# Recurrent read-out made token by token, its product then turned by TensorE

## The diff under test

The read-out's first two products (`read`) had the weights stationary and the queries moving, and gave the result with features on the partitions and tokens along the columns. They are now made with the queries stationary (64 columns of the array for each sequence, two halves) and the weights moving, and give tokens on the partitions. VectorE multiplies the gated result as before, but the product has to be turned before it can be the stationary operand of `output`. A new entry `turn_z` on PE transposes it (two 128x128 transposes into bank 1 of `spare`), and a new entry `z_keep` on ScalarE copies it to SBUF. `turn_z` stands before the third `x2` in PE's list. `z_keep` stands between the eviction `a2` of lot 1 and the eviction `output` in ScalarE's list. `output` on PE now waits for `z_keep`.

```
 PE_ORDER = (
 ...
-    ("x2t", 1, 1, 2), ("gram2", 1, 1, 1), ("x2", 1, 1, 2, 0), ("output", 1, 2, 1), ("poly2", 1, 1, 0),
+    ("x2t", 1, 1, 2), ("gram2", 1, 1, 1), ("turn_z", 1, 2, 1), ("x2", 1, 1, 2, 0), ("output", 1, 2, 1), ("poly2", 1, 1, 0),
 ...
-    ("x2t", 0, 0, 2), ("gram2", 0, 0, 1), ("x2", 0, 0, 2, 0), ("output", 0, 1, 1), ("poly2", 0, 0, 0),
+    ("x2t", 0, 0, 2), ("gram2", 0, 0, 1), ("turn_z", 0, 1, 1), ("x2", 0, 0, 2, 0), ("output", 0, 1, 1), ("poly2", 0, 0, 0),
 ...
 ACT_ORDER = (
 ...
-    ("x2", 1, 1, 1, 1), ("a2", 1, 1, 0), ("x2t", 1, 1, 2), ("a2", 1, 1, 1), ("output", 1, 2, 1), ("a2", 1, 1, 2),
+    ("x2", 1, 1, 1, 1), ("a2", 1, 1, 0), ("x2t", 1, 1, 2), ("a2", 1, 1, 1), ("z_keep", 1, 2, 1), ("output", 1, 2, 1), ("a2", 1, 1, 2),
 ...
-    ("a2", 0, 0, 1), ("output", 0, 1, 1), ("a2", 0, 0, 2), ("o_square", 0, 1), ("b2", 0, 0, 0), ("o_keep", 1, 2, 1),
+    ("a2", 0, 0, 1), ("z_keep", 0, 1, 1), ("output", 0, 1, 1), ("a2", 0, 0, 2), ("o_square", 0, 1), ("b2", 0, 0, 0), ("o_keep", 1, 2, 1),
 ...
-        zs, zg, zT = (sb(n, [P, 2, Q * CH]) for n in ("zs", "zg", "zT"))
+        zs, zg = (sb(n, [P, 2, D]) for n in ("zs", "zg"))
+        zT = sb("zT", [P, 2, H, P])
 ...
                 dst = spare_bank(b, ztd[x].sem, ztd[x].at(it, 2))
                 for m in (W0, W2):
-                    for i in range(Q):
-                        mm = pe.matmul(dst[:, (m * Q + i) * CH:(m * Q + i + 1) * CH], Wn[:, m, x, i, :],
-                                       qT[:, x, i % 2, i // 2, :], start=True, stop=True)
+                    for h in range(H):
+                        for b2 in range(2):
+                            mm = pe.matmul(dst[CH * b2:CH * b2 + CH, m * D + h * HD:m * D + (h + 1) * HD],
+                                           qT[:, x, h, b2, :], Wn[:, m, x, 2 * b2 + h, :], start=True, stop=True)
                 mm.then_inc(zp[x].sem, 1)
 
+            def turn_z(x, it, b):
+                pe.wait_ge(ztd[x].sem, ztd[x].at(it, 2))
+                dst = spare_bank(b, zrd[x].sem, zrd[x].at(it, 1))
+                for h in range(H):
+                    mm = pe.transpose(dst[:, h * P:(h + 1) * P], zg[:, x, h * HD:(h + 1) * HD], identf[:, :])
+                mm.then_inc(zrp[x].sem, 1)
+
             def output(x, it, b):
-                pe.wait_ge(ztd[x].sem, ztd[x].at(it, 2))
+                pe.wait_ge(zrd[x].sem, zrd[x].at(it, 1))
                 pe.wait_ge(wnd[x].sem, wnd[x].at(it, W1 + 1))
                 dst = spare_bank(b, obd[x].sem, obd[x].at(it, 1))
                 for i in range(Q):
                     b2, h = i // 2, i % 2
                     mm = pe.matmul(dst[CH * b2:CH * b2 + CH, h * HD:(h + 1) * HD],
-                                   zT[:, x, i * CH:(i + 1) * CH], Wn[:, W1, x, i, :], start=True, stop=True)
+                                   zT[:, x, h, CH * b2:CH * b2 + CH], Wn[:, W1, x, i, :], start=True, stop=True)
                 mm.then_inc(op[x].sem, 1)
 ...
+            def z_keep(x, it, b):
+                act.wait_ge(zrp[x].sem, zrp[x].at(it, 1))
+                if it:
+                    act.wait_ge(op[x].sem, op[x].at(it - 1, 1))
+                copy(zT[:, x, :, :].rearrange("p h t -> p (h t)"), spare[:, b, 0:D], zrd[x])
 ...
             def read(x, it, b):
                 v.wait_ge(zsd[x].sem, zsd[x].at(it, 1))
-                v.tensor_tensor(zg[:, x, :], spare[:, b, 0:Q * CH], zs[:, x, :], ALU.mult).then_inc(ztd[x].sem, 1)
+                if it:
+                    v.wait_ge(zrp[x].sem, zrp[x].at(it - 1, 1))
+                v.tensor_tensor(zg[:, x, :], spare[:, b, 0:D], zs[:, x, :], ALU.mult).then_inc(ztd[x].sem, 1)
                 v.wait_ge(ztd[x].sem, ztd[x].at(it, 1))
-                v.tensor_tensor(zT[:, x, :], spare[:, b, Q * CH:2 * Q * CH], zg[:, x, :], ALU.mult).then_inc(ztd[x].sem, 1)
+                v.tensor_tensor(zg[:, x, :], spare[:, b, D:2 * D], zg[:, x, :], ALU.mult).then_inc(ztd[x].sem, 1)
```

More of the change, by code:

```diff
@@ L617, in phase_fast_weights @@
         wnp, wnd = (sig(n, LOTS) for n in ("wnp", "wn"))
-        zp, zsd, op, obd = (sig(n, 1) for n in ("zp", "zs", "op", "ob"))
+        zp, zsd, zrp, zrd, op, obd = (sig(n, 1) for n in ("zp", "zs", "zrp", "zr", "op", "ob"))
         ztd = sig("zt", 2)
@@ L973, in _ @@
                 "row_sums": row_sums, "totals": totals, "gram": gram, "poly": poly, "x2t": x2t, "x2": x2,
-                "gram2": gram2, "poly2": poly2, "last": last, "back": back, "read": read, "output": output})
+                "gram2": gram2, "poly2": poly2, "last": last, "back": back, "read": read, "turn_z": turn_z, "output": output})
         @block.scalar
@@ L1018, in sigmoid_q @@
                 act.wait_ge(zp[x].sem, zp[x].at(it, 1))
-                act.activation(zs[:, x, :], spare[:, b, 0:Q * CH], ACT.Sigmoid).then_inc(zsd[x].sem, 1)
+                act.activation(zs[:, x, :], spare[:, b, 0:D], ACT.Sigmoid).then_inc(zsd[x].sem, 1)
+            def z_keep(x, it, b):
[3 more added lines that the diff above has]
+                copy(zT[:, x, :, :].rearrange("p h t -> p (h t)"), spare[:, b, 0:D], zrd[x])
             def output(x, it, b):
@@ L1082, in _ @@
                 "gate": sigmoid_gate, "x": evict_x, "xt": evict_xt, "x2t": evict_x2t, "x2": evict_x2, "a2": evict_a2,
-                "b2": evict_b2, "square": square, "w": evict_w, "read": sigmoid_q, "output": output})
+                "b2": evict_b2, "square": square, "w": evict_w, "read": sigmoid_q, "z_keep": z_keep, "output": output})
         @block.vector
```

## The computation

```
def newtonschulz5(G, steps=2):
    X = X / (norm(X) + 1e-07)
    for _ in range(steps):
        A = X @ X.transpose(0, 2, 1)
        Bm = b * A + c * (A @ A)
        X = a * X + Bm @ X
    return X

def step(carry, inp):
    gate = ki @ w0_
    hb = ki @ w2_
    ...
    w1_ = w1_ + newtonschulz5(einsum('bch,bcd->bhd', hidden * lr1i, vi))
    w0_ = w0_ + newtonschulz5(einsum('bcd,bch->bdh', ki * lr0i, dgba))
    w2_ = w2_ + newtonschulz5(einsum('bcd,bch->bdh', ki * lr2i, dhbm))
    w0_, w1_, w2_ = (each divided by its column norms, times the first norms)
    oi = silu(qi @ w0_) * (qi @ w2_) @ w1_
    return ((w0_, w1_, w2_), oi)
```

## Where the time went without the edit

| what | value |
|---|---|
| time, median of 3 runs | 1745.92 us (1744.22 to 1752.08) |
| the profiled execution's own time | 1740.17 us |
| its span | 1737.9 us |
| busy over the span | PE 90%, PEld 68%, DVE 66%, ACT 50%, POOL 47% |
| busy from 300 to 500 us, inside the recurrence (200 us) | PE 182.77, PEld 142.06, DVE 175.06, ACT 140.46, POOL 132.15 us |
| granted clock from 300 to 500 us | 1.00 |

### One profiled run, no edit

How to read it: one execution, slowest core, us unless ns; L and a number is a source line. 1 busy time by engine, 2 the same in 40 slices (tenths; PEclk the granted TensorE clock), 3 DMA queues, 4 the chain that set the end, 5 groups by cost and what they waited for, 6 DMA issues and landing times. The chain is left out here.

```text
span 1737.9 us, 40820 instructions
## 1 busy us (share of the span) xinstructions
PE 1572.6 (90%) x11171; PEld 1176.9 (68%) x11235; DVE 1144.8 (66%) x4093; ACT 877.1 (50%) x2156; POOL 815.6 (47%) x882
## 2 busy tenths in 40 slices
PE   7995899999999999999735999999999999998996
PEld 4664667777777777777623777777777777776674
DVE  5664778888888888888844544444444444433887
ACT  4773677676666666677621333333333333332221
POOL 2322334666666666666673333433433433432333
PEclk9996999999999999999967999999999999999999
DMA  3865354445554532233236555555555555324996
GB/s 135 260 221 165 109 168 126 146 155 158 165 154 156 159 97 84 87 94 96 68 115 182 156 162 161 161 171 153 160 168 164 159 166 185 87 55 105 266 301 180
DMA packets 260029, 263.25 MB, mean 151 GB/s; under 512 B 83563, under 2 KB 231385, under 8 KB 259824
## 3 DMA queue, kind: packets, MB, share of 16 engines
q1 hardware_dynamic: 196016, 170.45, 33.5%
q0 software_dynamic: 21504, 51.18, 8.4%
q10 hardware_dynamic: 42304, 39.08, 8.3%
HBM read 141.78 MB, written 127.18 MB: 155 GB/s over the span
## 5 line engine op out<-in xcount | busy, mean ns | idle before, releaser
L1700 POOL DMA_INDIRECT scratch_y<-e_eo,e_goes x256 | 251.8, 984 | 403.8 <-ACT e_eo L1790 336.1
L1726 PE MATMUL e_psGU<-wgu,e_xT 128*128 x1024 | 349.9, 464 | 3.8 <-ACT e_xT L1783 2.6
L1834 DVE COPY e_hT<-e_psH 88x256 f32<-88x256 f32 x256 | 107.7, 421 | 334.3 <-PE e_psH L1735 334.3
L1742 PE MATMUL e_psD<-wd,e_hT 88*128 x1024 | 263.6, 379 | 0.0
L1726 PEld LDWEIGHTS e_psGU<-wgu,e_xT 128*128 128x128 f32 x1024 | 186.0, 189 | 86.5 <-issue 16.2
L1369 POOL TENSOR_TENSOR f_wnr<-f_wss,f_half 128x4 f32<-128x4 f32 x96 | 112.1, 1168 | 197.4 <-DVE f_wss L1192 197.2
L1359 POOL DMA_INDIRECT scratch_buf<-rows,dest x180 | 183.2, 1018 | 44.2 <-issue 44.2
L1779 ACT ACTIVATE e_sgm<-e_psGU 128x176 f32<-128x176 f32 x256 | 81.2, 317 | 233.5 <-PE e_psGU L1726 207.2
L1742 PEld LDWEIGHTS e_psD<-wd,e_hT 88*128 88x128 f32 x1024 | 173.8, 190 | 14.3 <-issue 0.3
L1790 ACT ACTIVATE e_eo<-e_psD 128x256 f32<-128x256 f32 x256 | 98.1, 383 | 162.3 <-PE e_psD L1742 162.3
L1712 PEld LDWEIGHTS e_psX<-ident,e_xg 128*128 128x128 f32 x512 | 72.3, 141 | 76.3 <-issue 39.6
(11 more groups left out here) (303 smaller groups left out, 3724.2 us busy)
## 6 DMA issues: line engine op xcount, KB each, us to landing
e_xg<-scratch_buf ACTq DMA_DIRECT2D x256, 132.0 KB, 2.3
scratch_y<-f_blank SPq DMA_DIRECT2D x64, 384.0 KB
c_g<-scratch_y SPq DMA_DIRECT2D x64, 384.0 KB, 10.4
scratch_qkvT<-q_tT SPq DMA_DIRECT2D x16, 768.0 KB, 5.0
wgu<-in_wgT SPq DMA_DIRECT2D x64, 176.0 KB
wgu<-in_wuT SPq DMA_DIRECT2D x64, 176.0 KB
wd<-in_wdT SPq DMA_DIRECT2D x64, 176.0 KB
scratch_buf<-f_blank SPq DMA_DIRECT2D x65, 132.0 KB, 1.9
```

The lines of the kernel that those rows point to most:

```text
L1700: pool.indirect_dma_start(out=T["y"], out_offset=bass.IndirectOffsetOnAxis(goes[:, n:n + 1], 0), in_=eo[:, n % OB, :], in_offset=None, bou ...
L1726: mm = pe.matmul(psGU[:, j % 2, 0:2 * F], xT[:, j % 2, k, :], wgu[:, bass.ds(buf, 1), k, :].rearrange("p b n -> p (b n)"), start=(k == 0), ...
L1742: mm = pe.matmul(psD[:, j % 2, 0:D], hT[0:FH, j % 2, k, :], wd[0:FH, buf, k, :].rearrange("p b n -> p (b n)"), start=(k == 0), stop=(k == 1))
L1834: v.tensor_copy(hT[0:FH, b, :, :].rearrange("p k t -> p (k t)"), psH[0:FH, b, 0:2 * P]).then_inc(htd, 1)
```

## Forecast, written ahead of the run

The prediction took the four engines' waits for each other to bound the recurrence: 1.55 us lost in each of 32 half-steps, 1745.9 + 50 = 1796 us. It gave 1795 us, between 1774 and 1808 us.

## Measured

The kernel now needs 3.0% more time.

The changed kernel took 1801.21 us (median of 8 runs, 1794.17 to 1804.21) beside 1747.48 us for the kernel before (median of 8). The ratio is 1.0305 with a 95% interval of 1.0286 to 1.0325: slower by 3%, as forecast, with 1795 us given and 1808 us as the upper bound.

A forecast was written before the change was run, and what follows sets the result against it.

The forecast's parts named there:

- The faster read-out buys nothing: PE's read-out: 1.98 us to about 1.3, saving 0.65 us, which only lengthens the 0.76 us wait for VectorE's renormalisation.
- Output starts 1.7 us later: PE's output waits for the copy behind a2 of lot 1, starting near 498.45 us instead of 496.75.
- The delay goes on to VectorE and nothing gives it back: Behind output, VectorE already waits 1.26 us for PE's product; the half-step shifts by 1.55 us, bar a few issue gaps.
- The transposes fit into the stall: On PE, the two added transposes, 0.41 us, fit into the stall before output.
- The forecast's 32 times 1.55 us: Whole recurrence: each of 32 half-steps loses 1.55 us, 50 us in all, added to 1745.9 us.
- The strongest rival forecast: Upstream slack lets the copy come in time; PE's net saving shows, about 11 us, 1735 us; over 0.5% faster had 3%.

## Looking back

### Why the prediction was right, and what it missed

The change made the kernel slower by about 3% (1747.5 to 1801.2 us, 53.7 us), and the forecast of 1795 us, about 50 us of loss, came out close. The main cause is a wait: TensorE's entry `output` now waits for a copy that stands late in ScalarE's list, and TensorE holds up everything behind output. Put alone on the old kernel, with the old read-out and no transposes, this copy and its wait made 1798.7 us (ratio 1.0292). The same copy with nobody waiting for it made 1757.7 us (ratio 1.0049). The recurrence consists of 32 half-steps, one for each tile of 128 tokens, and TensorE makes in each of them, in this order, the read-out, gate, hidden_base, output and hidden_back (gate, hidden_base and hidden_back are products of the other group of sequences). A usual half-step took 22.19 us in the old kernel, 22.50 with the unread copy, 23.63 with the copy as output's operand, and 23.70 in the changed kernel.

Point by point:

- **The faster read-out buys nothing.** Right, with a saving too small in the forecast. It was put at 0.65 us, from two times the 0.66 us of eight like records, and measured 0.89 (1.98 to 1.09 us for sixteen records): the second eight add only 0.43 us. The wait for VectorE's renormalisation right behind it grew from 0.76 to 1.43 us. With the token-wise read-out alone (its product not turned, which leaves the transposition out) the kernel took the time of before, 1749.7 us, ratio 1.0005 (0.9989 to 1.0021), and the usual half-step was 22.19 us, as before. The Trainium skill says in "TensorE: Matmul & The Clock Gate", section "LDWEIGHTS (loading the stationary operand)", that a weight load's time goes by its number of columns. The traces agree in direction: a load of the read-out took about 137 ns for 64 columns and 192 ns for 128, which is less than a factor of two.
- **Output starts 1.7 us later.** Right. From the start of hidden_base to output it was 2.44 us and is 4.18 us, 1.74 us more. The sum used the place where the copy would stand (0.48 us after the start of the eviction a2 of lot 1), 0.4 us for the copy (measured 0.43) and 0.14 us for the hand-over (measured 0.15: the copy ends at 520.99, output starts at 521.14). With the copy moved one entry ahead on ScalarE, TensorE's wait fell from 1.10 to 0.62 us and the half-step from 23.70 to 23.21 us: the position of the copy sets the loss. The same page of the Trainium skill, section "Architectural detail: the array is 16× 32×32, not 1× 128×128", says that ScalarE's queue is strictly first in, first out, and that TensorE's can pull weight loads ahead of products in flight. The traces agree: while output waited 1.10 us, no later product started.
- **The delay goes on to VectorE and nothing gives it back.** Right. VectorE's wait for hidden_back grew from 1.26 to 2.73 us. Only 0.27 us came back between output and hidden_back, and 1.51 us were left of each usual half-step, where 1.55 had been forecast. The forecast did not name a smaller cost of the copy: when nobody waits for it, the half-step is still 0.31 us longer, since output's eviction frees the bank later and TensorE's next turn waits 0.39 us for it. In the changed kernel that turn waits for nothing, so the cost does not add to the loss there.
- **The transposes fit into the stall.** Right in the changed kernel: TensorE waits 1.10 us with them and 1.63 us with the copy alone, and the half-steps differ by 0.07 us. It holds only while there is a stall. With output moved behind hidden_back, the wait for the copy was gone (4.52 us from hidden_base to hidden_back, as before the change), but the half-step was still 22.89 us and the time 1784.3 us, since output then stood between hidden_back and the gradients, which started 0.70 us later than before, and seven half-steps had a fall of the clock.
- **The sum had no term for the clock.** This was missed. 31 half-steps at 1.51 us make 46.8 us of the 55.1 us more between the first and the last read-out. The other 8 us are five half-steps in which the granted clock fell to about half (in one of them 0.53 over 3.4 us, behind TensorE's wait of 1.44 us for VectorE), and 128x512 products took 0.63 us in place of 0.38. The forecast's 32 times 1.55 us, 49.6 us, was a little too much for the waits and had nothing for the clock, and the two errors partly cancel: that the total came within 4 us of the measured loss is in part luck. The same page of the Trainium skill, section "HAM oscillation — how this bites in real kernels", tells of a kernel whose TensorE falls back to the lower level because it waits for DMA between its bursts of products. The traces here show no such wait: the five falls of the changed kernel stand at the end of, or up to 1.7 us behind, waits of 1.4 to 1.8 us for VectorE, and what decides in which half-step they come is not settled. Four products of the identity that filled the stall at output left 0.15 us of it and did not remove the falls (four long half-steps, 1801.9 us); they left the wait of 1.43 us for VectorE, behind which the falls stand.

The strongest rival forecast had been that the copy comes in time and TensorE's net saving shows, 1735 us. Neither half of it happened: the copy came 1.1 us too late for TensorE even behind the transposes, and the saving shows nowhere.

### What to carry to other kernels

An operand that passes through one more engine costs what the queue of that engine makes it wait, not what the copy takes: 0.43 us of copying made a loss of 1.51 us a half-step, since ScalarE had one eviction in hand and one more ahead of it in its list when the copy's input was there, and TensorE's list holds hidden_back behind output. Before a step is made cheaper, look at what ends the wait right behind it; here 0.89 us of TensorE's time turned into 0.67 us of waiting for VectorE. If such a copy is needed, find its place in both lists first: here one entry less ahead of it gave back 0.49 us, the full time of that entry, and the consumer must not stand in front of work that another engine is already waiting for.

### What was not expected of the hardware

In the kernel before, the granted clock was 1.00 in every half-step but the last. In every kernel with an extra copy there are falls to half for some 3.5 us, in a few half-steps. TensorE's busy time does not order them, here over the 500 us from 300 to 800 us:

| kernel | TensorE busy, us | falls |
|---|---|---|
| before | 457.3 | 0 |
| the copy added, nobody waits for it | 452.6 | 2 |
| token-wise read-out alone | 442.8 | 0 |
| changed, the stall at output filled | 440.4 | 3 |
| changed, output moved later | 440.3 | 4 |
| changed, the copy one entry ahead | 429.5 | 1 |
| the copy and its wait added alone | 428.8 | 5 |
| changed | 420.7 | 3 |

Outside this stretch there are more, also two with the token-wise read-out alone, near the two ends of the recurrence. A fall cost 1.6 to 1.8 us in the changed kernel, and 0.7 us with the unread copy.

Their places are not random. Half-steps are counted here from the start of one read-out to that of the next. In the changed kernel and its three variants, the falls from the fifth half-step to the 28th begin 4 to 5.3 us after the start of a read-out, 0.4 to 1.9 us behind the end of TensorE's wait of 1.4 to 1.8 us for VectorE. With the copy and its wait alone that wait is shorter, and five of the falls stand at the end of output's wait of 1.63 us, as here, where output took 1.13 us in place of 0.67:

```profile
425.17 1.13 PE L920 MATMUL spare<-f_Wn,f_zT 128*64 128x128 f32 x8 [1.63 <-ACT f_zT L979]
424.80:428.20 3.40, 2.70 (x19) 2.09 (x20) 0.28 (x1) 0.75 (x4) 2.63 (x4) 0.50 1.01 338
```

A wait of this length is not enough, since most half-steps have it and no fall, and it is not needed, since the two falls of the kernel with the unread copy begin 1.7 us after the start of a read-out, with no wait of over 0.3 us in the 4 us before. They also come at equal distances: in the changed kernel in the 6th, 15th and 24th half-step and one more in the 28th, with the stall filled in the 6th, 14th and 22nd and again in the 28th, with output moved later in the 5th, 10th and 15th, then in the 17th, 22nd and 27th, and in the 28th. This would fit half-steps that drift against something with a period of its own; no run tests it, and what sets their places stays open.
